# Which engine issues six small DRAM writes: the row maxima of an audio tower layer, from SyncE to ScalarE

## The chip, the cores and the metric

The kernel runs on all 8 cores of one Trainium2 chip. Two cores share one of the four sequences: both compute the first two blocks for the whole sequence, and each computes the last block for half of its query rows. No core talks to another. The metric is the device time in microseconds of the slowest core, from one launch; lower is better. The clock of TensorE (PE) was granted at or near its full level of 2.4 GHz on every core throughout.

## The reference, cut to what matters

```python
h = tok(x)                       # x: 4 sequences of 750 (749 leave) by 192: gated convolution block
h = h + attn(layernorm(h))       # 12 heads of 16, causal
h = h + ffn(layernorm(h))        # 3 experts, each an attention with 64 features, gated by the top 2
# attn:
att = einsum('bhqd,bhkd->bhqk', q, k) / sqrt(16)
att = where(causal, att, -inf)
att = softmax(att)               # the row maximum is taken off ahead of the exponential
y = einsum('bhqk,bhkd->bhqd', att, v)
```

The change is in `attn`: in how the row maxima of the scores reach the second pass over the scores.

## The kernel before, in words

**Tiling.** The 750 positions are two halves (`u` = 0, 1) of three tiles of 125. The 12 heads are three groups (`g`) of four. The queries and keys are split into bf16 parts, stacked in DRAM (`pw` writes them, `ld` loads the stacks back into `qs` and `ks`), so that a product of 96 rows has f32 accuracy.

**Two passes over the scores.** The first pass (`s1`, L670 and L672) puts queries on the PSUM rows, and VectorE (DVE) takes each row's maximum (L1104, L1106). The second pass (`s2`, L688) puts keys on the rows, so a query's maximum has to lie along the columns: it is two more rows of `qs` (98 rows in place of 96), against rows of -1 in `ks`. ScalarE (ACT) then takes the exponential out of PSUM into `pt` (L881), POOL masks the diagonal (L1344), and PE multiplies with the values (`pv`, L707).

**How the maxima get there.** For each group and half, in four steps: `ms` splits the maxima in two bf16 parts (DVE); `mt` transposes the 24 columns (4 heads, 3 tiles, 2 parts) on PE (L677), and ACT copies the result, 24 rows by 125 in bf16, from PSUM to `mrow` (L914); `md` writes `mrow` to `rowsd` in DRAM (L551) and, when the write has landed (semaphore `rows_w`), reads it back as two long rows of `qs` (L553). The two DMAs are issued by SyncE (SP). `s2` of this group and half waits for the read (`rows_r`). There are six such sets, called here by group and half: in the order of `mt` they are (0,0), (2,0), (1,0), (0,1), (1,1), (2,1).

**Order.** All work stands in one list, `ORDER`, merged from lanes by a string written by hand. Every engine goes through this list from its start and issues what is its own; within an engine nothing overtakes. SP's own items are `pw`, `ld`, `md` and the output's stores. Around the change its order is: the loads `ld` for half 1 of groups 0 and 1, `md` of (0,0), of (1,0), of (2,0), the stack writes `pw` of the third part, `md` of (0,1), `ld` of group 2, `md` of (1,1), `md` of (2,1), the stores. PSUM is a ring of six banks: an `s1`, `s2` or `mt` starts when the step that had its banks before is done (`OLD`), for `s2` that is the exponential on ACT, for `s1` the reduction on DVE, for `mt` ACT's copy. Warm-up matmuls (`WARMERS`, L605), whose result nobody reads, stand ahead of some steps.

The semaphore of a step is reached by `done(...)`: `finished["mt"]` counts ACT's copies.

Of the kernel before, what the change touches and what calls it, by code (L numbers as in the profile page):

```python
# [20 lines left out]
ACT = mybir.ActivationFunctionType  # L21
# [8 lines left out]
P, NT = 125, 6  # L30
TT = 3
# [4 lines left out]
HG, NG = 4, 3  # L36
# [258 lines left out]
def audio_tower(nc, xt, w96, w128, cols, rows, out):  # L295
    with ExitStack() as ctx:
# [38 lines left out]
        mrow = sb("mrow", [2 * HG * TT, NG, 2, P], BF16)  # L335
# [62 lines left out]
        rowsd = nc.dram_tensor("rowsd", [NG, 2, 2 * HG * TT, P], BF16, kind="Internal").ap()  # L398
# [8 lines left out]
        finished = {k: sem(f"done_{k}") for k in KINDS}  # L407
# [11 lines left out]
        rows_w = [[sem(f"rows_w{g}{u}") for u in HALVES] for g in range(NG)]  # L419
# [16 lines left out]
        def done(*key):  # L436
            return finished[kind(key)], COUNT[key] * (TT if key[0] in DONE_BY_TILE else 1)
# [15 lines left out]
        def ring(key):  # L453
            a = BANK * FIRST[key]
            return ps[:, a:a + BANK * banks_of(key)]
# [38 lines left out]
        @block.sync  # L494
        def _(sp):
            sp.dma_start(xT[:, :, 0:XCUT], xt[:, :, 0:XCUT]).then_inc(x_in[0], 16)
            sp.dma_start(gated(W3, 0), gated(w128, 0)).then_inc(w3_in[0], 16)
            sp.dma_start(xT[:, :, XCUT:T], xt[:, :, XCUT:T]).then_inc(x_in[1], 16)
            for n in range(1, MI):
                sp.dma_start(gated(W3, n), gated(w128, n)).then_inc(w3_in[n], 16)  # L500
            sp.dma_start(W3[:, :, O_OUT:W128], w128[:, :, O_OUT:W128]).then_inc(wo_in, 16)
            sp.dma_start(W[:, :, O_QK:O_PROJ], w96[:, :, O_QK:O_PROJ]).then_inc(wq_in, 16)
            sp.dma_start(R[:, :], rows).then_inc(r_in, 16)
            sp.dma_start(W[:, :, O_PROJ:O_WP], w96[:, :, O_PROJ:O_WP]).then_inc(wf_in, 16)
            for o in (0, HD):
                for p, e, k, p0, n in WP_ROWS:
                    sp.dma_start(Wp[o + p:o + p + n, e, :], w96[p0:p0 + n, k, O_WP:W96]).then_inc(wp_in, 16)
            for key in ORDER:
                what = key[0]
                if what == "kz":  # L510

                    sp.wait_ge(*done("kz"))
                    sp.dma_start(ks[STACK:STACK + 2].rearrange("p u h c -> p (u h) c"),
                                 minus[:, :].unsqueeze(1).to_broadcast([2, 2 * H, HTP])).then_inc(minus_in, 16)
                elif what == "pw":

                    _, n, u = key
                    sp.wait_ge(*done("kz"))
                    for part, written in enumerate((halfway("qk", n, u), halfway("sp", n, u), done("sp", n, u))):
                        sp.wait_ge(*written)  # L520
                        for block in BLOCKS:
                            tile, p0, side, _, heads = block
                            if tile != n or (side and not part):
                                continue
                            own = parts[p0:p0 + DH * heads, u, tile]
                            if side:
                                a, z_ = ((0, 2), (2, 3))[part - 1]
                                sp.dma_start(stackd[block][u, a:z_].rearrange("r p t -> p r t"), own[:, a:z_]
                                             ).then_inc(stack_w[block][part - 1], 16)
                            else:  # L530
                                r0, count = RUNS[part]
                                src = own[:, part:part + 1].to_broadcast([DH * heads, count, HTP])
                                sp.dma_start(stackd[block][u, r0:r0 + count].rearrange("r p t -> p r t"), src
                                             ).then_inc(stack_w[block][part], 16)
                elif what == "ld":

                    _, n, u = key
                    for block in sorted(SENT[n], key=lambda b: b[2]):
                        _, _, side, h0, heads = block
                        for n_read, (r0, count) in enumerate(RUNS[::-1] if side else ((0, len(QPARTS)),)):  # L540
                            if n_read == 0 or count == 3:
                                for landed in stack_w[block][:1] if side and n_read == 0 else stack_w[block]:
                                    sp.wait_ge(landed, 16 * (u + 1))
                            sp.dma_start((qs, ks)[side][DH * r0:DH * (r0 + count), u, h0:h0 + heads].rearrange("p h t -> p (h t)"),
                                         stackd[block][u, 0:count].rearrange("r (i h) t -> (r i) (h t)", h=heads)
                                         ).then_inc(stack_r[n][u], 16)
                elif what == "md":

                    _, g, u = key
                    sp.wait_ge(*done("mt", g, u))  # L550
                    sp.dma_start(rowsd[g, u], mrow[:, g, u, :]).then_inc(rows_w[g][u], 16)  # L551
                    sp.wait_ge(rows_w[g][u], 16)
                    sp.dma_start(qs[STACK:STACK + 2, u, HG * g:HG * (g + 1), 0:HALF],  # L553
                                 rowsd[g, u].rearrange("(a h t) c -> a h (t c)", a=2, h=HG)).then_inc(rows_r[g][u], 16)
                elif what == "st":

                    for j in (0, 2):
                        sp.wait_ge(*tile_of(done("p2", ADDED[-1]), j))
                        sp.dma_start(out[:, j], res[:, j, :]).then_inc(stored, 16)
                    sp.wait_ge(stored, 16 * TT)  # L560
# [228 lines left out]
        def _(act):  # L789
# [10 lines left out]
            for key in ORDER:  # L800
                what = key[0]
                ins = None
                if what == "cv":

                    _, k, u = key
# [5 lines left out]
                    ins = nc.scalar.activation(cv[:, k, half(u)], d[:, 1:1 + HALF], ACT.Identity,  # L811
                                               scale=Cc[:, w + 1:w + 2], bias=Cc[:, w + TAPS:w + TAPS + 1])
                    if k in CONV_BY_POOL:
# [3 lines left out]
                        for n, t in enumerate(OUTER):  # L817
                            a, z_ = tap_range(u, t)
                            ins = nc.scalar.activation(scaled[:, n, a:z_], d[:, t + a:t + z_], ACT.Copy, scale=Cc[:, w + t:w + t + 1])  # L819
                    ins.then_inc(half_done[kind(key)], 1)  # L820
                    ins = None
                elif what == "th":

                    _, k, u = key
# [4 lines left out]
                    ins = nc.scalar.activation(th[:, n % 2, :], cv[:, k, half(u)], ACT.Tanh, scale=0.5)  # L829
# [5 lines left out]
                elif what == "hs":  # L835

                    _, k, u = key
# [9 lines left out]
                elif what == "y":  # L847
                    u = key[1]
                    act.wait_ge(*full(*key))
                    ins = nc.scalar.activation(y[:, tiles(u), :], three(ring(key), D), ACT.Copy, scale=1 / 16)  # L850
                elif what in ("nt", "ot", "n2"):
                    u = key[1]
                    dst = {"nt": nT, "ot": yT, "n2": nT2}[what]
                    act.wait_ge(*full(*key))
                    ins = nc.scalar.activation(dst[:, :, half(u)], pair(ring(key), KH), ACT.Copy)  # L855
                elif what == "qk":

                    _, n, u = key
# [4 lines left out]
                elif what == "sp":  # L863

                    _, n, u = key
# [3 lines left out]
                elif what == "s2":  # L869
                    _, g, u, i, h = key  # L870
# [5 lines left out]
                    if h == 0 and n >= PSLOTS:  # L876
# [4 lines left out]
                    ins = nc.scalar.activation(  # L881
                        heads_pt[:, n % PSLOTS, h:h + heads, a:HALF],
                        ring(key)[0:P, :].rearrange("p (h c) -> p h c", h=heads)[:, :, 0:HALF - a],
                        ACT.Exp, scale=DH ** -0.5)
                elif what == "ya":
                    _, g, u = key
# [5 lines left out]
                    ins = nc.scalar.activation(ysb[:, n % 2, :], acc[:, o:o + HALF], ACT.Copy)  # L892
                elif what == "fk":

                    _, e, u = key
# [7 lines left out]
                    ins = nc.scalar.activation(fq[:, e, 1 + HALF * u:1 + HALF * u + n], d[0:HD, 0:n], ACT.Identity, bias=bias[0:HD])  # L903
                elif what == "v":
                    u = key[1]
                    act.wait_ge(ones, 2)
                    act.wait_ge(*full(*key))
                    for t in range(TT):
                        ins = nc.scalar.activation(vaug[:, TT * u + t, :, 0:DH], ring(key)[0:P, 256 * t:256 * t + D].rearrange(
                            "p (h c) -> p h c", c=DH), ACT.Copy)  # L910
                elif what == "mt":
                    _, g, u = key
                    act.wait_ge(*full(*key))
                    ins = nc.scalar.activation(mrow[:, g, u, :], ring(key)[0:2 * HG * TT, 0:P], ACT.Copy)  # L914
                elif what == "vg":

                    u = key[1]
# [3 lines left out]
                    for t in range(TT):  # L921
                        ins = nc.scalar.activation(v2[:, TT * u + t, :, 0:HD], ring(key)[0:P, 256 * t:256 * t + D].rearrange(
                            "p (h c) -> p h c", c=HD), ACT.Copy)
# [7 lines left out]
                elif what == "qh":  # L931
# [4 lines left out]
                    ins = nc.scalar.activation(qa[0:HD, e, :, 0:P], src, ACT.Copy, scale=HD ** -0.5)  # L936
# [512 lines left out]
```

## Time and profile before

| | |
|---|---|
| median of 3 runs | 194.47 us (193.82 to 195.18) |
| the profiled execution's own time | 192.85 us |
| its span, slowest core (core 5) | 191.1 us |
| spans of the eight cores | 186.8 to 191.1 us |
| busy, core 5 | PE 92%, DVE 61%, ACT 50%, POOL 32% of the span |
| SP waiting for `mrow` / for a landed write of it | 22.5 us / 15.7 us in total |

A row of a timeline gives the start in us from the span's start, the duration in us, the engine (with a q: its queue, where DMAs are issued), the line, the operation, what it writes and reads, how many were merged, and in brackets the idle time before it and what ended that. A row of the chain gives the start, the duration, the engine and line. A row of a source line gives the shortest, the median and the longest duration in ns and the first and last start in us.

### The profile page before, as it was taken

The page shows a single profiled execution, that of the slowest core. Times are in us where ns is not written, and L with a number is a line of the kernel's source. Part 1 is how long each engine was busy: PE and PEld are TensorE (multiplying, and loading weights), DVE is VectorE, ACT ScalarE, POOL GpSimd, SP SyncE. Part 2 cuts the span into 40 slices and gives each one's busy share as a digit, 9 for nine tenths or more (in the row PEclk, how much of TensorE's full clock was granted, in tenths as well). Part 3 has the DMA queues.
Part 4 walks back from the last instruction along what each step waited for, and adds up shares of the span by engine and source line. Part 5 has one row for each costly group of instructions (what it writes and reads, how often), then busy time and mean ns, then how long its engine had stood idle before and what let it go on. Part 6 is the DMA issues. An engine that isn't in the chain of part 4 may idle for free.

```text
span 191.1 us, 3356 instructions; the slowest of 8 cores (186.8 to 191.1 us)
## 1 busy us (share of the span) xinstructions
PE 176.4 (92%) x1174; PEld 113.0 (59%) x1174; DVE 116.7 (61%) x252; ACT 95.6 (50%) x177; POOL 61.3 (32%) x90
## 2 busy tenths in 40 slices
PE   7999999899999797997899999999999989999990
PEld 2455697799594364752445557443435836757890
DVE  4159985088369746950787879765011452999852
ACT  3056674222451023040267653679895586989730
POOL 5009486611501933050033300061603055093000
PEclk9999999999999999999999999999999999999998
DMA  4999310000069989564021310000000000000001
GB/s 107 197 269 202 116 32 0 0 2 3 0 147 94 175 194 158 59 153 91 6 67 32 85 40 3 3 0 5 1 3 0 2 0 2 0 3 0 3 0 60
DMA packets 8958, 11.06 MB, mean 58 GB/s; under 512 B 1242, under 2 KB 7665, under 8 KB 8942
## 3 DMA queue, kind: packets, MB, share of 16 engines
q1 hardware_dynamic: 8460, 10.44, 27.0%
q10 hardware_dynamic: 482, 0.41, 1.0%
q8 instruction: 10, 0.16, 0.4%
q14 instruction: 6, 0.05, 0.1%
HBM read 7.87 MB, written 2.94 MB: 57 GB/s over the span
## 4 chain that ended last, share of the span: by engine, by line
PE 57%; DMA 13%; DVE 12%; ACT 9%; issue 4%; SPq 2%; POOL 1%; DVEq 0%; ACTq 0%
PE ps L636 10%; PE ps L707 8%; PE ps L567 8%; PE ps L688 7%; PE ps L670 5%; PE ps L605 4%; DMA ks<-stack11d 4%; DMA stack11d<-parts 4%; PE ps L576 4%; DMA ks<-stack21d 3%; PE ps L598 3%; DMA stack20d<-parts 3%; ACT pt L881 2%; PE ps L770 2%; DVE m L1106 2%
## 5 line engine op out<-in xcount | busy, mean ns | idle before, releaser
L881 ACT ACTIVATE pt<-ps 125x750 f32<-125x750 f32 (+2 forms) x42 | 31.7, 796 | 15.7 <-PE ps L688 15.4
L605 PE MATMUL ps<-warm 128*128 128x512 bf16 x130 | 30.2, 379 | 0.0
L670 PE MATMUL ps<-ks,qs 96*128 96x375 bf16 (+2 forms) x108 | 21.4, 288 | 4.3 <-DMA ks<-stack11d 2.6
L1344 POOL TENSOR_SCALAR_AFFINE_SELECT pt<-pt 125x500 f32<-125x500 f32 x18 | 11.2, 634 | 40.1 <-ACT pt L881 40.1
L1104 DVE TENSOR_REDUCE m<-ps 125x1 f32<-125x625 f32 (+1 forms) x24 | 20.3, 870 | 5.5 <-PE ps L672 5.4
L1106 DVE TENSOR_REDUCE m<-ps 125x2 f32<-125x750 f32 (+3 forms) x18 | 17.8, 1020 | 8.8 <-PE ps L672 8.8
L605 PEld LDWEIGHTS ps<-warm 128*128 128x128 bf16 x130 | 12.5, 98 | 13.8 <-issue 0.4
L688 PE MATMUL ps<-qs,ks 98*128 98x375 bf16 (+2 forms) x108 | 19.3, 289 | 1.0 <-DVE m L1104 0.4
L636 PE MATMUL ps<-hs,ws 128*128 128x376 f32 x108 | 19.0, 335 | 0.1
L636 PEld LDWEIGHTS ps<-hs,ws 128*128 128x128 f32 x108 | 18.5, 188 | 0.6 <-issue 0.6
L707 PE MATMUL ps<-pt,vaug 125*32 125x375 f32 (+2 forms) x216 | 17.8, 418 | 0.1
L567 PE MATMUL ps<-nT,W 96*128 96x375 f32 x48 | 16.6, 484 | 1.0 <-ACT nT L855 1.0
L670 PEld LDWEIGHTS ps<-ks,qs 96*128 96x128 bf16 x108 | 8.9, 98 | 12.1 <-issue 6.1
L688 PEld LDWEIGHTS ps<-qs,ks 98*128 98x128 bf16 x108 | 8.0, 98 | 10.5 <-ACT pt L881 4.6
L672 PE MATMUL ps<-mask_q,idb 125*128 125x125 bf16 x72 | 14.2, 219 | 0.0
L567 PEld LDWEIGHTS ps<-nT,W 96*128 96x128 f32 x48 | 8.6, 189 | 6.5 <-issue 1.1
L1291 POOL TENSOR_TENSOR cv<-cv,scaled 128x375 f32<-128x375 f32 (+2 forms) x6 | 6.6, 1098 | 11.6 <-ACT scaled L819 11.3
L1121 DVE RECIPROCAL rl<-ps 125x12 f32<-125x12 f32 x6 | 1.4, 230 | 13.6 <-PE ps L715 13.6
L1325 POOL TENSOR_TENSOR rs<-va,expo 125x3 f32<-125x3 f32 x4 | 3.4, 856 | 19.4 <-DVE va L995 19.4
L845 ACT ACTIVATE tg<-ps 128x750 f32<-128x750 f32 x6 | 4.8, 802 | 8.9 <-PE ps L636 8.9
L1028 DVE SCALAR_TENSOR_TENSOR cv<-ps,Cc,cv 128x375 f32<-128x375 f32 (+2 forms) x12 | 7.2, 606 | 3.1 <-ACT cv L811 2.8
L576 PE MATMUL ps<-W,nT 96*125 96x192 f32 (+1 forms) x48 | 9.0, 340 | 0.0
(162 smaller groups left out, 305.0 us busy)
## 6 DMA issues: line engine op xcount, KB each, us to landing
W<-w_dram SPq DMA_DIRECT2D x3, 384.0 KB, 8.9
qs<-stack00d SPq DMA_DIRECT2D x2, 567.0 KB, 5.7
R<-rows_dram SPq DMA_DIRECT2D x1, 626.5 KB
W<-w_dram SPq DMA_DIRECT2D x1, 600.0 KB, 17.2
stack00d<-parts SPq DMA_DIRECT2D x2, 283.5 KB, 7.0
qs<-stack20d SPq DMA_DIRECT2D x2, 283.5 KB, 3.7
ks<-stack11d SPq DMA_DIRECT2D x2, 283.5 KB, 6.9
W<-w_dram SPq DMA_DIRECT2D x1, 432.0 KB, 11.6
```

The source lines that it names most:

```text
L567: mm = nc.tensor.matmul(d[0:m, 0:z_ - a], W[:, k, o:o + m], src[:, k, a:z_], start=(k == 0), stop=(k == NK - 1))
L576: mm = nc.tensor.matmul(d[0:P, step * t:step * t + width], src[:, k, P * (first + t):P * (first + t + 1)], w[k], start=(k == 0), stop=(k = ...
L605: nc.tensor.matmul(acc[:, 0:BANK], warm[:, 0:128], warm[:, :], start=True, stop=True)
L636: mm = nc.tensor.matmul(d[:, BANK * s:BANK * s + FCUT], gated(wsum[a], n)[:, k, 128 * s:128 * (s + 1)], hsum[b][:, k, u], start=(k == a == ...
L670: nc.tensor.matmul(d[0:WL, c + HALF * v:c + HALF * v + n], q, ks[0:STACK, v, HG * g + h + k, 0:n], start=True, stop=(v < u))
L672: mm = nc.tensor.matmul(d[0:WL, c + P * i:c + P * (i + 1)], idb[0:P, 0:WL], mask_q[:, :], start=False, stop=True)
L688: mm = nc.tensor.matmul(d[0:WL, c:c + HALF - a], stationary(ks, HG * g + h + k, i), qs[:, u, HG * g + h + k, a:HALF], start=True, stop=True)
L707: mm = nc.tensor.matmul(acc[VS * h:VS * (h + 1), o + c:o + HALF], vaug[:, i, HG * g + h, :], heads_pt[:, slot, h, c:HALF], start=(i == 0), ...
L881: ins = nc.scalar.activation(heads_pt[:, n % PSLOTS, h:h + heads, a:HALF], ring(key)[0:P, :].rearrange("p (h c) -> p h c", h=heads)[:, :, ...
L1104: ins = nc.vector.tensor_reduce(dst, ring(key)[0:P, C1:C1 + z0], AX.X, ALU.max)
L1106: ins = nc.vector.tensor_reduce(dst, ring(key)[0:P, :].rearrange("p (h c) -> p h c", h=heads)[:, :, 0:z0], AX.X, ALU.max)
L1344: ins = nc.gpsimd.affine_select(out=diag, in_=diag, compare_op=ALU.is_ge, fill=0.0, base=0, pattern=[[0, HG], [1, P]], channel_multiplier=-1)
```

## The change

The write of `mrow` to DRAM is taken out of SP's `md` and put on ACT's queue: behind its copy ACT now waits for the copy's own semaphore and issues the DMA. The read back, and the wait for the landed write, stay with SP. Nothing else changes: same sizes, same semaphores, same order.

```diff
@@ sync
                 elif what == "md":
                     _, g, u = key
-                    sp.wait_ge(*done("mt", g, u))
-                    sp.dma_start(rowsd[g, u], mrow[:, g, u, :]).then_inc(rows_w[g][u], 16)
                     sp.wait_ge(rows_w[g][u], 16)
                     sp.dma_start(qs[STACK:STACK + 2, u, HG * g:HG * (g + 1), 0:HALF],
                                  rowsd[g, u].rearrange("(a h t) c -> a h (t c)", a=2, h=HG)).then_inc(rows_r[g][u], 16)
@@ scalar
                 elif what == "mt":
                     _, g, u = key
                     act.wait_ge(*full(*key))
-                    ins = nc.scalar.activation(mrow[:, g, u, :], ring(key)[0:2 * HG * TT, 0:P], ACT.Copy)
+                    nc.scalar.activation(mrow[:, g, u, :], ring(key)[0:2 * HG * TT, 0:P], ACT.Copy).then_inc(finished["mt"], 1)
+                    act.wait_ge(*done(*key))
+                    act.dma_start(rowsd[g, u], mrow[:, g, u, :]).then_inc(rows_w[g][u], 16)
```

## Rows read from the trace of the kernel before

**Rows 1.** Spans by core: from the first to the last instruction, granted clock.
```profile
core 5: 191.1 us, clock 0.997
```
**Rows 2.** Chain that ended last, core 5: start us, us, what.
```profile
120.04 0.81 ACT pt L881
120.89 0.44 PE ps L670 x2
...
130.57 1.13 PE ps L688 x6
```
**Rows 3.** SP's timeline, core 5: writes L551 and reads L553 of the maxima.
```profile
83.95 0.30 SPq L551 DMA_DIRECT2D rowsd<-mrow  x1
91.10 0.68 SPq L553 DMA_DIRECT2D qs<-rowsd  x1
...
120.01 0.30 SPq L551 DMA_DIRECT2D rowsd<-mrow  x1
121.36 0.64 SPq L553 DMA_DIRECT2D qs<-rowsd  x1
129.63 0.30 SPq L551 DMA_DIRECT2D rowsd<-mrow  x1
132.67 0.61 SPq L553 DMA_DIRECT2D qs<-rowsd  x1
```
**Rows 4.** PE's timeline, core 5: restart, first use of (0,0), first use of (2,1).
```profile
91.06 0.38 PE L670 MATMUL ps<-ks,qs 96*128 96x375 bf16 x2 [1.55 <-DMA ks<-stack11d]
...
93.86 0.48 PE L688 MATMUL ps<-qs,ks 98*128 98x375 bf16 x2
...
135.77 0.81 PE L688 MATMUL ps<-qs,ks 98*128 98x375 bf16 x4
```
**Rows 5.** Timeline of core 7: read of (0,0), PE's restart, first use.
```profile
85.49 0.68 SPq L553 DMA_DIRECT2D qs<-rowsd  x1
...
86.70 0.38 PE L670 MATMUL ps<-ks,qs 96*128 96x375 bf16 x2
...
89.51 0.48 PE L688 MATMUL ps<-qs,ks 98*128 98x375 bf16 x2
```
**Rows 6.** ACT's timeline, core 5: copies L914, each with ACT's next instruction.
```profile
83.68 0.25 ACT L914 ACTIVATE mrow<-ps 24x125 bf16<-24x125 f32 x1
84.45 0.52 ACT L867 ACTIVATE parts<-rest 128x375 bf16<-128x375 f32 x1 [0.53 <-DVE rest L1088]
...
103.79 0.27 ACT L914 ACTIVATE mrow<-ps 24x125 bf16<-24x125 f32 x1
104.66 0.80 ACT L881 ACTIVATE pt<-ps 125x750 f32<-125x750 f32 x1 [0.60 <-PE ps L688]
...
119.72 0.27 ACT L914 ACTIVATE mrow<-ps 24x125 bf16<-24x125 f32 x1 [0.51 <-PE ps L677]
120.04 1.48 ACT L881 ACTIVATE pt<-ps 125x750 f32<-125x750 f32 x2
...
129.34 0.26 ACT L914 ACTIVATE mrow<-ps 24x125 bf16<-24x125 f32 x1
129.68 4.41 ACT L881 ACTIVATE pt<-ps 125x750 f32<-125x750 f32 x6
```
**Rows 7.** DMA issues by source line, core 5: what the issuing queue spends on each.
```profile
L551 SPq DMA_DIRECT2D rowsd<-mrow x6: 295/298/469, 84.0 to 129.6; - x6
...
L559 SPq DMA_DIRECT2D out_dram<-h x2: 268/272/277, 186.7 to 187.4; - x2
...
L971 ACTq DMA_DIRECT2D out_dram<-h x1: 517/517/517, 187.1 to 187.1; - x1
...
L796 ACTq DMA_DIRECT2D W<-w_dram x1: 690/690/690, 0.8 to 0.8; - x1
```
**Rows 8.** DMA queues of core 5: packets, MB, share of 16 engines' span.
```profile
q1 hardware_dynamic: 8460, 10.44, 27.0%
q10 hardware_dynamic: 482, 0.41, 1.0%
```

## The prediction

> **What bounds the kernel now.** I read the spans of the cores first. The time is that of the slowest core, core 5, with a span of 191.1 us [rows 1]; the clock is granted nearly in full on all eight, so the cores differ by something else. Then the chain that ended last, in order of time. In the attention stretch, from about 91 to 147 us, it runs along PE with short excursions to ACT and DVE; two places of it lie where the change acts: at 120.04 us PE waits for an exponential of ACT and goes on at 120.89, and at 130.57 it goes on with six products of the second pass [rows 2]. What the reader is to see is that no piece of this chain is a write or a read of the maxima. Then SP's timeline, for the DMAs that are moved: a write of the maxima takes from 1.35 us (120.01 to 121.36) to 7.15 us (83.95 to 91.10) until SP issues the read behind it, and the last one 3.04 us (129.63 to 132.67) [rows 3]. So there is long waiting on SP, and the question is whether anybody waits for SP. Last, ACT's timeline around its six copies, to see what stands right behind each, because that is what the new instruction will push back [rows 6].
>
> **Part 1, what is taken from SP.** Six waits and six issues of about 0.30 us [rows 7]. SP has nothing else to do at these times: it waits for the copy before the issue and for the landing behind it. Their removal gives nothing in itself. What it can give is an earlier write, where SP was busy or its queue was full, and so an earlier read. (0,0) is the one place of weight: its write goes out at 83.95 behind the loads of the stacks on SP's queue, and the read is issued at 91.10 [rows 3], 0.04 us behind the moment at which PE restarts on the last of those loads [rows 4]. On ACT's queue the write no longer stands behind the loads. But the read, still SP's, does: it can be issued from about 85.3 us (83.95 + 1.35), and then waits in the same queue for the same loads.
>
> Does an earlier read matter? Core 7 answers that. There the read is issued at 85.49, 1.21 us ahead of PE's restart at 86.70, and the first use starts at 89.51, 2.81 us behind the restart [rows 5]. On core 5 the read is 0.04 us behind the restart, so 1.25 us later in relation, and the first use is at 93.86, 2.80 us behind the restart [rows 4]. The distance is the same, so the read isn't what the first use waits for; reductions on DVE and warm-up matmuls fill those 2.8 us. Gain: 0. For (2,1) the read is issued at 132.67 [rows 3] and used at 135.77 [rows 4], 3.10 us later; a read needs no more than the 2.76 us from 91.10 to 93.86, as the one of (0,0) shows [rows 3, 4], so here too it is not late. Of the others SP merely stops waiting: (2,0), which today stands behind the read of (1,0) on SP, is written as soon as its copy is done, but used last of the three. Gain: 0.
>
> **Part 2, what is added to ACT.** Behind each copy a wait for the copy itself, and one DMA issue. ACT can't start its next instruction until the issue is over. The wait is cheap: SP, which waits for the same semaphore, starts 0.02 us behind the copy's end (83.68 + 0.25 = 83.93, SP at 83.95) [rows 3, 6]. I take 0.03 us. The issue itself doesn't exist on ACT in this trace, so I bound it. From below, the same write on SP: 0.30 us. From above, the dearest issue that ACT makes: 0.69 us, of a large load at the start. Between them is the one pair of like shape on both: a store of the output costs 0.27 us on SP and 0.52 on ACT [rows 7], 0.25 us more. Carrying that difference over, 0.30 + 0.25 = 0.55 us. I take 0.55 because it is the nearest row: the same direction (to DRAM), ACT, and late in the kernel. With the wait each addition is 0.58 us, counted from the copy's end. The gap that ACT has today before a following exponential (0.05 to 0.08 us) hardly shrinks, so some 0.56 us is what an exposed one moves.
>
> Where is it exposed? [rows 6] for all four lines that follow:
> - (0,0): copy ends 83.93, new end 84.51; the next instruction starts at 84.45. A delay of at most 0.1 us to a split of the keys, which is used long after. PE has warm-up matmuls and then a wait for loads until 91.06 [rows 4]. Cover: complete. (2,0) and (1,0), whose rows aren't shown, have idle ACT behind them for longer than any issue of [rows 7] lasts, and cost nothing.
> - (0,1): copy ends 104.06, new end 104.64; the next exponential starts at 104.66, because it waits for PE. Cover just suffices: 0. At 0.69 us it would cost 0.12.
> - (1,1): copy ends 119.99, next exponential at 120.04, on the chain [rows 2]. Exposed: 0.56 us. PE waits for this exponential now, so all of it is passed on.
> - (2,1): copy ends 129.60, the next exponential at 129.68 is the first of six without a gap. The products at 130.57 [rows 2] take over PSUM banks that these free. Exposed: 0.56 us.
>
> Nothing gives the delay back afterwards: PE works in order, and every later wait in this stretch is for work that PE itself released. Sum: 2 x 0.56 = 1.1 us, with bounds of 2 x 0.31 = 0.6 and 2 x 0.70 + 0.12 = 1.5.
>
> **Part 3, the writes among the loads.** The writes of (0,0) and (2,0) now run beside the loads for which PE waits 1.55 us at 91.06 [rows 4]. The price, from what SP's queue did in all: 10.44 MB in 8460 packets took 27.0% of 191.1 us on all 16 engines, 51.6 us [rows 1, 8]. Two writes are 12 KB (24 x 125 x 2 bytes each, the form in [rows 6]) and, at a packet for each of 24 rows, 48 packets: 0.06 us by bytes, 0.29 by packets. I take 0.1. From below it is nothing.
>
> **The sum.** 1.1 + 0.1 = +1.2 us. The profiled execution would go from 192.85 to 194.05 us. Its time is 1.6 us under the median of the runs shown; the additions don't depend on that, so the forecast is 194.47 + 1.2 = 195.7 us.
>
> **Rivals.**
> *The issue is cheap or finds cover.* If ACT issues this write as quickly as SP, and the second one is taken up in the pipelining of the exponentials, the sum is 0 to 0.6 us: 194.5 to 195.1. For it: 0.30 us is the measured price of this very DMA. Against it: the pair of like shape, 0.27 and 0.52 [rows 7].
> *Faster: the first read was late after all.* The three runs shown are above the profiled execution, so loads may land later there than in the trace. A write stuck behind them makes the read late; freed, it doesn't. Price: the writes outside the loads differ by 3.04 - 1.35 = 1.69 us [rows 3]; a read later by that would keep PE waiting for at most 1.69 us, and this would come back. Net 1.2 - 1.7 = -0.5: 194.0 us. It decides from the point where the read lands later than 2.80 us behind PE's restart. Against it: the same 2.80 and 2.81 us on two cores with reads 1.25 us apart [rows 4, 5]. The Trainium skill, "DMA: Bandwidth & Descriptors", section on queues, rings and completion order, has each DMA engine go round between the queue rows packet by packet; by that rule the write does get past the loads. That ACT has a row of its own the trace shows, as q10 with 0.41 MB [rows 8]; that the engines alternate, no row here shows.
> *Slower by more: the loads stand still for the writes.* If each write holds up the loads for all of its 1.35 us [rows 3], PE's restart on core 5 moves by up to 2.7 us, which on this core has no slack (it already waits 1.55 us [rows 4]): 1.1 + 2.7 = 3.8 us, 198.3; half of that gives 196.9. It decides from the first tenth of a microsecond on a core where the loads come last. Against it: the size, 12 KB.
>
> **How the numbers follow.** Forecast (two exposed issues, 195.1 to 196.3): 0.53. Cheap or covered: 0.22. Faster: 0.10. Slower by more: 0.15. To leave out no more than 2 in 10 the range reaches from 194.0, the faster case's time, to 197.2, a little above half the price of the slower one. A change of 1% (1.9 us) is about what a measurement of this kernel can tell from none. Above 196.4 lie most of the slower case and a little of the forecast's upper end, where issues cost 0.69 us: 0.20. Under 192.5 lies only a tail of the faster case: 0.05. Within: 0.75.
>
> **What would show it.** In the changed kernel ACT's queue has six issues behind L914's copies, of about 0.55 us; the exponentials behind (1,1) and (2,1) start some 0.6 us behind their copies and not 0.05; the one behind (0,1) still starts about 0.6 us behind its copy's end, and waits for PE. SP's first read is issued at about 85 to 86 us, and PE's first use of it is still 2.8 us behind the restart. I am wrong if that distance shrinks, if the issues are near 0.3 us, if PE makes good the 0.56 us further on, or if the loads land later than before by more than they vary between cores.

## The result and the profile after

The changed kernel takes 195.52 us (median of 7 runs, 195.19 to 196.51), the kernel before on the same chip 194.51 (7 runs). The ratio is 1.0067 with a 95% interval of 1.0034 to 1.0100: +1.0 us, a small loss. Two of the runs before (197.21 and 197.23 us) count as slow, over 1.5% above its fastest, and the ratio leaves them out; the profiled execution of the last experiment below counts as slow too, but its clock is full in the stretch that is read there. The profiled execution of the changed kernel took 195.19 us; its slowest core is core 1. Between the two edits all line numbers are 2 lower (the copy is L912, the exponentials L879, PE's products L668 and L686); the new DMA is L914, and behind it the numbers are those of before.

Spans (core, span, granted clock), to read against [rows 1]:

```profile
core 1: 193.5 us, clock 1.000
```

The slowest span is 2.4 us longer, but that isn't the price of the change. PE's timeline of that core shows its restart on the last load of the stacks, the first use of (0,0) and the first use of (2,1), as in [rows 4]:

```profile
92.38 0.37 PE L668 MATMUL ps<-ks,qs 96*128 96x375 bf16 x2
...
95.17 0.48 PE L686 MATMUL ps<-qs,ks 98*128 98x375 bf16 x2
...
137.81 0.81 PE L686 MATMUL ps<-qs,ks 98*128 98x375 bf16 x4
```

The restart itself comes 1.32 us later than in [rows 4]. Two of the moved writes run beside the loads that it waits for, so it is not out of the change's reach; whether they delay it is taken up with the first experiment. But it moves by more than that from execution to execution and from core to core (86.70 on core 7 before [rows 5], 94.76 on one core of an experiment below whose writes are all SP's). So I measure from the restart to the end of the span, from unrounded times: 101.09 us here, 100.08 on core 5 before. This stretch hardly varies: 100.08 to 100.30 us on the eight cores before (median 100.18), 101.07 to 101.16 on the eight after (median 101.11). The difference of the medians, 0.93 us, agrees with the 1.0 us of the timed runs. All later comparisons use this stretch, and "from restart to end" means it.

ACT's timeline of core 1 shows where it goes. Each copy L912 now has its issue L914 behind it; the answers to [rows 6]:

```profile
86.50 0.25 ACT L912 ACTIVATE mrow<-ps 24x125 bf16<-24x125 f32 x1
86.78 0.53 ACTq L914 DMA_DIRECT2D rowsd<-mrow  x1
...
105.11 0.27 ACT L912 ACTIVATE mrow<-ps 24x125 bf16<-24x125 f32 x1
105.41 0.30 ACTq L914 DMA_DIRECT2D rowsd<-mrow  x1
105.98 0.80 ACT L879 ACTIVATE pt<-ps 125x750 f32<-125x750 f32 x1 [0.60 <-PE ps L686]
...
121.04 0.26 ACT L912 ACTIVATE mrow<-ps 24x125 bf16<-24x125 f32 x1 [0.51 <-PE ps L675]
121.33 0.30 ACTq L914 DMA_DIRECT2D rowsd<-mrow  x1
121.73 1.48 ACT L879 ACTIVATE pt<-ps 125x750 f32<-125x750 f32 x2 [0.43 <-PE ps L686]
...
131.03 0.26 ACT L912 ACTIVATE mrow<-ps 24x125 bf16<-24x125 f32 x1
131.32 0.30 ACTq L914 DMA_DIRECT2D rowsd<-mrow  x1
131.72 4.41 ACT L879 ACTIVATE pt<-ps 125x750 f32<-125x750 f32 x6 [0.43 <-PE ps L686]
```

Behind (0,1) the gap between the copy's end and the exponential is 0.60 us as before: PE ends it, the issue lies inside. Behind (1,1) and (2,1) it is 0.43 us, where [rows 6] have 0.05 and 0.08. The bracket names PE there too, but PE had long been done; what was late is ACT's own issue. Counted from the restart, the exponential behind (1,1) starts 0.37 us later than before (121.73 - 92.38 against 120.04 - 91.06), the one behind (2,1) 0.72 us, so 0.35 more. PE takes this over: its use of (2,1) is 137.81 - 92.38 = 45.43 us behind the restart, before 135.77 - 91.06 = 44.71, also 0.72 later.

On these two cores that leaves 1.01 - 0.72 = 0.29 us. ACT's timeline has one more place where the two kernels part, in the tail: the first copy of keys into `ka` behind the last norm. The row of before (core 5), then that of after (core 1):

```profile
159.19 0.57 ACT L900 ACTIVATE ka<-ps,Cc 64x375 fp32r<-64x375 f32 x1 [1.68 <-PE ps L567]
```

```profile
161.51 0.57 ACT L898 ACTIVATE ka<-ps,Cc 64x375 fp32r<-64x375 f32 x1 [1.96 <-PE ps L565]
```

ACT idles 0.28 us longer ahead of it, while PE's rows up to there keep their distance. So the rows of these two cores show three steps, 0.37, 0.35 and 0.28, where two were forecast. Their sum is 1.00 us, and on every core ACT's store of the output comes 0.93 to 1.01 us later than before, counted from the restart. The medians differ by less because on cores 0, 2, 4 and 6 the stretch behind the start of that store is 0.06 to 0.14 us shorter than before; no run tests why.

The issues by line, the answers to [rows 7], core 1 (shortest, median, longest in ns; first and last start):

```profile
L914 ACTq DMA_DIRECT2D rowsd<-mrow x6: 296/296/532, 86.8 to 131.3; - x6
L551 SPq DMA_DIRECT2D qs<-rowsd x6: 588/637/672, 92.4 to 134.1; - x6
```

```profile
L971 ACTq DMA_DIRECT2D out_dram<-h x1: 275/275/275, 189.4 to 189.4; - x1
```

The new issue costs 0.30 us, and only the first of the six 0.53 (0.57 on the even cores). The last row holds the surprise: ACT's store of the output, 0.52 us in [rows 7] and unchanged in the code, now takes 0.28. The queues of core 1, against [rows 8]: 216 packets, 36 for each write, went from q1 to q10.

```profile
q1 hardware_dynamic: 8244, 10.41, 26.6%
q10 hardware_dynamic: 698, 0.44, 1.1%
```

Last, the early read. SP's and PE's timelines of core 5 after: the first read of the maxima, and PE's restart.

```profile
88.96 0.67 SPq L551 DMA_DIRECT2D qs<-rowsd  x1
```

```profile
89.54 0.38 PE L668 MATMUL ps<-ks,qs 96*128 96x375 bf16 x2
```

On this core the write of (0,0) is issued by ACT at 84.15 us, and SP still waits 4.8 us for it; on core 1 it is issued at 86.78 and the read at 92.42, 5.6 us later. The trace's semaphore events put the write's landing 0.1 us behind that of the last load (88.94 and 88.83 on core 5), and 0.1 to 0.2 us behind it on all cores. In this execution ACT's own queue did not let the write land ahead of the loads; further down, one core of the kernel after with six instructions more shows that it can. The DMA queues of core 5 in the 2.3 us behind the issue, and then in the next 1.9 us (packets, MB, share of 16 engines):

```profile
q1 hardware_dynamic: 89, 0.35, 93.9%
...
q1 hardware_dynamic: 65, 0.25, 54.6%
q10 hardware_dynamic: 72, 0.01, 5.7%
```

No packet of q10 runs in the first 2.3 us; then the 72 of both early writes, (0,0) and (2,0), run between q1's last 65. With no loads about, at 118.50 us on the same core, the first packet runs 0.8 us behind the issue, so some 1.5 us of the late start belong to this place. The Trainium skill, "DMA: Bandwidth & Descriptors", section on queues, rings and completion order, says that the increment of a DMA's semaphore lands only when every earlier write of that DMA engine has, across its queues; the landing times agree. The rule that the prediction took from the same section, that the engines go round between the queues, agrees with the second of these stretches alone. Whether the order of the increments or the late start of the packets decides here, no run separates.

### The profile page after: what moved, and what is told of

It is laid out like the page before. It is cut to its first block, busy times and chain, and to the rows that moved or that the text cites. A ratio compares the mean times of both kernels' runs of the same rounds, so it can differ in the third digit from the quotient of the medians.

```text
span 193.5 us, 3356 instructions; the slowest of 8 cores (188.3 to 193.5 us)
## 1 busy us (share of the span) xinstructions
PE 176.3 (91%) x1174; PEld 113.1 (58%) x1174; DVE 116.8 (60%) x252; ACT 95.6 (49%) x177; POOL 61.3 (32%) x90
## 4 chain that ended last, share of the span: by engine, by line
PE 61%; DMA 11%; DVE 11%; ACT 8%; issue 3%; SPq 2%; POOL 1%; ACTq 0%; DVEq 0%
PE ps L634 10%; PE ps L705 8%; PE ps L565 7%; PE ps L603 7%; PE ps L686 7%; PE ps L668 6%; DMA stack11d<-parts 5%; PE ps L574 5%; DMA ks<-stack11d 3%; PE ps L596 3%; ACT pt L879 2%; PE ps L768 2%; DMA stack20d<-parts 2%; DVE mf L1223 2%; PE ps L757 1%
## 5 line engine op out<-in xcount | busy, mean ns | idle before, releaser
L879 ACT ACTIVATE pt<-ps 125x750 f32<-125x750 f32 (+2 forms) x42 | 31.7, 796 | 16.4 <-PE ps L686 16.3
L668 PE MATMUL ps<-ks,qs 96*128 96x375 bf16 (+2 forms) x108 | 21.4, 288 | 6.1 <-DMA ks<-stack21d 2.8
L686 PE MATMUL ps<-qs,ks 98*128 98x375 bf16 (+2 forms) x108 | 19.2, 289 | 1.4 <-issue 0.6
L668 PEld LDWEIGHTS ps<-ks,qs 96*128 96x128 bf16 x108 | 8.9, 98 | 14.0 <-issue 9.0
L686 PEld LDWEIGHTS ps<-qs,ks 98*128 98x128 bf16 x108 | 8.1, 98 | 10.8 <-ACT pt L879 4.6
```

The lines of the kernel that those rows point to most:

```text
L668: nc.tensor.matmul(d[0:WL, c + HALF * v:c + HALF * v + n], q, ks[0:STACK, v, HG * g + h + k, 0:n], start=True, stop=(v < u))
L686: mm = nc.tensor.matmul(d[0:WL, c:c + HALF - a], stationary(ks, HG * g + h + k, i), qs[:, u, HG * g + h + k, a:HALF], start=True, stop=True)
L879: ins = nc.scalar.activation(heads_pt[:, n % PSLOTS, h:h + heads, a:HALF], ring(key)[0:P, :].rearrange("p (h c) -> p h c", h=heads)[:, :, ...
```

## The experiments

The theory at this point: the loss is made of the issues that stand between a copy and an exponential for which PE waits. The rivals: the early writes disturb the loads; the waits cost and not the issues; ACT loses an issue's time wherever the issue stands; and, for the third step, that it follows from the later exponentials or from the DMAs, and not from where the instruction stands in ACT's stream. Times from restart to end are medians over eight cores.

| kernel | ACT instructions | from restart to end, us | ratio to before |
|---|---|---|---|
| before | 249 | 100.18 | |
| after | 255 | 101.11 | 1.0067 [1.0034, 1.0100] |
| late writes on SP | 253 | 100.14 | 1.0037 [0.9997, 1.0077] |
| late writes alone on ACT | 251 | 101.10 | 1.0069 [1.0033, 1.0105] |
| late writes twice | 257 | 101.71 to 104.21 | 1.0070 [1.0022, 1.0118] |
| waits without issues | 252 | 100.28 | one time: 194.98, before 194.88 |
| before, 6 instructions more | 255 | 100.46 | one time: 194.55, before 194.43 |
| before, 12 more | 261 | 100.14 | one time: 196.6, before 194.43 |
| after, issue of (1,1) later | 255 | 100.76 | 1.0029 [0.9990, 1.0068] |
| after, 6 instructions more | 261 | 100.84 | 1.0011 [0.9968, 1.0053] |
| issues behind the exponential | 261 | 100.11 | 0.9975 [0.9934, 1.0016] |

The timed ratios alone couldn't sort these kernels: the intervals are 0.7 to 1.0% wide, a step is 0.28 to 0.37 us, under 0.2%. One row shows it best: 196.6 us for a kernel whose stretch is as short as before's, because its slowest core restarted at 94.76 us. On that core the granted clock was 0.50 from 72 to 74 us, ahead of everything that differs between these kernels; such falls between 68 and 80 us stand in some cores of all the profiled executions but that of before, whose timed runs have lower mean clocks on some cores too (down to 0.98 in fast ones), and are a part of what the whole time varies by.

**Only four of the writes on ACT; those of (1,1) and (2,1) back on SP.** In the copy's branch:

```diff
+if (g, u) not in ((1, 1), (2, 1)):
     act.wait_ge(*done(*key))
     act.dma_start(rowsd[g, u], mrow[:, g, u, :]).then_inc(rows_w[g][u], 16)
@@ sync: SP waits for the copy and writes these two, as before
```

> The writes of (1,1) and (2,1) go back to SyncE, the other four stay with ScalarE. Measure: the time from PE's restart (its first product on the last stack loads, ahead of which PE waits for them) to the end of the span; it is 100.0 to 100.3 us on the eight cores of the kernel before and 101.1 to 101.2 on those of the changed kernel. Theory (the loss is two issues that stand between ScalarE's copy and an exponential that PE waits for, 0.35 to 0.37 us each, and a third step of 0.27 us on ScalarE at line 900 of before): the two steps are gone, 100.2 us, or 100.4 if the third step stays; time 0.99 to 1.003 of before. Rival (writes that run beside the stack loads cost the time): the two early writes are still ScalarE's, so the loss stays in full, 1.007 of before, and shows ahead of the restart and not behind it. Rival (any issue on ScalarE costs its 0.3 us wherever it stands): 4 of 6 stay, 100.8 us.

From restart to end 100.14 us, no step on ACT. The early writes on ACT's queue, beside the loads, cost nothing in this stretch. Ahead of it, the time from the last load's issue to its landing is 6.13 us in the mean of the cores of the kernel after, before 6.12; the mean restart is at 90.2 us after, at 89.0 before, and at 91.1 in a kernel whose writes are all SP's (twelve more instructions, below). So the rival of the disturbed loads, as a loss of 1.3 us or more, falls. A cost of 0.1 us would not be seen: single cores lie between 4.5 and 7.8 us before, and the interval of the timed ratio reaches to 1.0077.

**The reverse: only (1,1) and (2,1) on ACT.**

```diff
+if (g, u) in ((1, 1), (2, 1)):
     act.wait_ge(*done(*key))
     act.dma_start(rowsd[g, u], mrow[:, g, u, :]).then_inc(rows_w[g][u], 16)
@@ sync: SP writes the other four
```

> Only the writes of (1,1) and (2,1) are ScalarE's, the other four are SyncE's as before. Theory (two exposed issues): the gap between ScalarE's copy and the exponential behind it is 0.4 us at both places and not 0.05 to 0.08, and the time from PE's restart to the end is 100.9 us (100.2 and two steps of 0.35), with 101.1 if the third step of 0.27 us at line 900 appears too; 1.003 to 1.007 of before. Rival (writes beside the stack loads): as before, 100.2 us and 1.000.

101.10 us: two issues alone make the whole loss, but not in the same parts. ACT's timeline, core 2, at (1,1) and (2,1):

```profile
121.58 0.57 ACTq L919 DMA_DIRECT2D rowsd<-mrow  x1
122.25 1.48 ACT L882 ACTIVATE pt<-ps 125x750 f32<-125x750 f32 x2 [0.70 <-PE ps L689]
...
131.85 0.30 ACTq L919 DMA_DIRECT2D rowsd<-mrow  x1
132.24 4.41 ACT L882 ACTIVATE pt<-ps 125x750 f32<-125x750 f32 x6 [0.43 <-PE ps L689]
```

The write of (1,1) is now ACT's first write to DRAM, and it is the one that takes 0.57 us; the step there is 0.64, the second 0.35. The third step is absent. That the total equals that of after is chance: 0.27 more at the first issue, 0.28 less in the tail.

**Each late write issued twice**, the second into a buffer that nobody reads.

```diff
 act.dma_start(rowsd[g, u], mrow[:, g, u, :]).then_inc(rows_w[g][u], 16)
+if (g, u) in ((1, 1), (2, 1)):
+    act.dma_start(spared[g], mrow[:, g, u, :]).then_inc(spare_w, 16)
```

> The changed kernel with the suspected cost doubled: at (1,1) and (2,1) ScalarE issues the write a second time, to DRAM that nobody reads (the end waits for both). Theory (the price of an exposed issue is its time on ScalarE's queue): each exponential starts 0.30 us later than in the changed kernel, gap 0.73 us in place of 0.43, and 101.1 becomes 101.7 us from the restart to the end. Rival (the price is the wait for the copy, with the issue itself beside it): gap stays near 0.45 us and 101.1 stays.

ACT's timeline, core 3, at (2,1):

```profile
131.39 0.30 ACTq L917 DMA_DIRECT2D rowsd<-mrow  x1
131.72 0.44 ACTq L919 DMA_DIRECT2D spared<-mrow  x1
132.26 4.41 ACT L882 ACTIVATE pt<-ps 125x750 f32<-125x750 f32 x6 [0.90 <-PE ps L689]
```

The gap is 0.90 us, 0.47 more than after (0.42 on the even cores): this second write takes ACT's queue 0.38 to 0.44 us and not 0.30. Twice that on top of two single issues without the third step (100.84 below) is 101.78, and three cores show 101.71 to 101.81; ACT's idle time ahead of `ka` is 1.68 there. The other five took 102.8 to 104.2 us, which the theory did not foresee. On all five the granted clock fell, on three of them (2, 5 and 7) behind (2,1). PE of core 5 in stretches of 2 us (busy, instructions, granted clock, DMA):

```profile
130.00:132.00 2.00, 1.05 (x8) 1.00 0.03 6
132.00:134.00 2.00, 1.84 (x10) 0.66 0.06 15
134.00:136.00 2.00, 2.00 (x14) 0.50 0.00 0
136.00:138.00 2.00, 2.00 (x24) 0.99 0.00 0
```

PE waits 1.11 us for the late exponentials, and then the grant falls to 0.50, the level of 1.2 GHz, and is back some 3 us later. On cores 3, 4 and 6 a wait of 1.05 to 1.11 us at the same place left the clock at 1.00. In the kernel after, the wait there is 0.64 us and the clock stays at 1.00. Core 0 had such a fall right behind the restart, for which PE had waited 2.39 us. On core 1 one issue of the second write took 1.32 us, PE waited 1.97 us behind (1,1), and the clock was at 0.50 from 126 to 128 us; why that issue took so long, no run shows.

**The waits without the issues.** ACT waits for its own copy at all six places; SP writes.

```diff
     act.wait_ge(*done(*key))
-    act.dma_start(rowsd[g, u], mrow[:, g, u, :]).then_inc(rows_w[g][u], 16)
@@ sync: SP waits for the copy and writes, as before
```

> SyncE issues all six writes as before; ScalarE only waits behind each copy until the copy is done. Theory (the issue is the price): the gap between copy and exponential at (1,1) and (2,1) goes from 0.05 and 0.08 us to at most 0.15, 100.2 to 100.4 us from the restart to the end. Rival (the wait is the price): the gap is 0.3 to 0.4 us without any issue, 100.9 us.

100.28 us. On core 4 the exponentials start 0.11 and 0.12 us behind the copies' ends, before 0.06 and 0.07 on the same core: a wait costs about 0.05 us, the issue the rest of the 0.36.

**Six instructions more on ACT in the kernel before**, as many as the change adds, and no DMA: 12 waits on counts reached long ago (`reached` stands for six such pairs of a semaphore and its count), behind the copy of (2,0).

```diff
+if (g, u) == (2, 0):
+    for n in range(12):
+        act.wait_ge(*reached[n % 6])
```

> The kernel before, with SyncE issuing every write; behind ScalarE's copy of (2,0) stand 12 waits on counts reached long before, which make 6 instructions more on ScalarE: 255, as in the kernel after, against 249. ScalarE issues no DMA. Theory (the third step of the kernel after, 0.27 us at the accumulation of keys that starts the tail, depends on where that instruction stands in ScalarE's stream): ScalarE's idle time ahead of it is 1.95 us and not 1.68, and from PE's restart to the span's end it is 100.45 us and not 100.18; no steps behind the copies of (1,1) and (2,1). Rival (the third step comes from the DMAs that ScalarE issues or from the later start of its exponentials): 1.68 us, 100.2 us.

ACT's timeline, core 6:

```profile
160.78 0.57 ACT L900 ACTIVATE ka<-ps,Cc 64x375 fp32r<-64x375 f32 x1 [1.97 <-PE ps L567]
```

The 0.28 us are there, at the same instruction, with every write issued by SP. From restart to end 100.46 us. The rival falls: the third step needs neither a DMA on ACT nor later exponentials.

**Twelve more**, by the same lines with 24 waits.

> As the kernel with 6 such instructions, but with 12 of them. Theory of the place in the stream: the 0.27 us lie somewhere else (at another instruction of ScalarE, perhaps where nobody waits for it) or are larger at the same one; from restart to end between 100.2 and 100.7 us. Rival (neither place nor number matters): the same as the kernel before, 100.2 us and 1.68 us of idle time.

100.14 us, and 1.68 us of idle time again: it is not the number of instructions as such that costs. What is left is which instruction stands at a certain place in the stream; that is argued, not shown. A view of the DMA queues hints at the place. The last 8 KB packet of the instruction queue q14 starts at 162.20 us on core 1 after, 0.1 us behind the second copy into `ka`; at 161.47 on core 5 before, some instructions further on; and with twelve more at 158.13 on core 3, in an earlier group of such copies. It moves with the number of instructions on ACT: in all eleven kernels, on every core, it starts while ACT is at its 185th to 190th instruction of the trace. The rows, in stretches of 1 us (after, core 1, from 161.4) and of 2 us (twelve more, core 3, from 157):

```profile
q14 instruction: 1, 0.01, 3.2%
```

```profile
q14 instruction: 1, 0.01, 1.0%
```

That this fetch is ACT's, and that it has to do with the step, no row says. The packet itself can't be what holds the copy: on core 1 after it starts 0.69 us behind the start of the copy that comes late (161.51). The Trainium skill, "Runtime: NRT & Kernel Launch", section on the mechanics of instruction fetch, has each engine's instructions brought in blocks by a DMA of its own while it runs, and calls the cost of crossing a block's border mostly hidden; if this is such a border, it is not hidden here, with 0.28 us on the path.

**The kernel after with the issue of (1,1) moved** behind the second exponential that follows.

```diff
+if key == ("s2", 0, 1, 2, 2):          # exponentials' branch
+    ins.then_inc(finished[kind(key)], 1)
+    ins = None
+    act.wait_ge(*done("mt", 1, 1))
+    act.dma_start(rowsd[1, 1], mrow[:, 1, 1, :]).then_inc(rows_w[1][1], 16)
```

> The kernel after, with one issue moved: that of (1,1) stands not behind its copy, but behind the last exponential of the second pass over u = 1 that follows it, where ScalarE is idle for about 1.1 us. Theory (what costs is an issue between a copy and an exponential for which PE waits): the step of 0.37 us behind the copy of (1,1) goes, that behind (2,1) stays at 0.35; from restart to end 100.5 us, or 100.8 where the third step stays; ratio to the kernel before 1.002 to 1.004. The read of (1,1) comes about 2 us later and is still in time for its use. Rival (ScalarE loses the time of an issue wherever it stands): 101.1 us as after. Rival (the read becomes late): a wait of PE at the first use of (1,1), and more than 101.1 us.

100.76 us: one step gone, the other (0.36) and the third still there. ACT's timeline, core 4:

```profile
121.96 0.26 ACT L917 ACTIVATE mrow<-ps 24x125 bf16<-24x125 f32 x1 [0.51 <-PE ps L675]
122.28 0.80 ACT L879 ACTIVATE pt<-ps 125x750 f32<-125x750 f32 x1
122.94 0.29 ACTq L887 DMA_DIRECT2D rowsd<-mrow  x1
122.98 0.79 ACT L879 ACTIVATE pt<-ps 125x750 f32<-125x750 f32 x1
```

The issue stands behind the second exponential in the program, and yet it starts at 122.94, ahead of that exponential's start at 122.98, while the first still runs. So the issue was free not because ACT was idle, as I had expected, but because ACT's queue issues while an activation that was handed over earlier waits or runs.

**The kernel after with six instructions more**, by the lines above behind the issue of (2,0).

> The kernel after, all six writes issued by ScalarE, with 12 satisfied waits (6 instructions) more behind the issue of (2,0): 261 instructions on ScalarE. Theory (the third step of the kernel after is a matter of the place in ScalarE's stream, which 6 instructions move away and 12 instead of 6 over the kernel before have been seen to move): the two steps of 0.37 and 0.35 us behind (1,1) and (2,1) stay, the third goes, ScalarE's idle time ahead of the accumulation of keys is back at about 1.68 us, and from PE's restart to the span's end it is 100.85 us; ratio to the kernel before 1.003 to 1.006, though the kernel does more than the one after. Rival (the third step follows from the DMAs that ScalarE issues): 101.1 us or more.

ACT's timeline, core 4:

```profile
162.02 0.57 ACT L898 ACTIVATE ka<-ps,Cc 64x375 fp32r<-64x375 f32 x1 [1.68 <-PE ps L565]
```

100.84 us: the third step goes, by adding work, and the two issues remain, 100.84 - 100.18 = 0.66 us.

The same core shows the early read that the prediction had in mind: ACT's write of (0,0), SP's read, PE's restart and first use.

```profile
86.94 0.57 ACTq L914 DMA_DIRECT2D rowsd<-mrow  x1
...
92.03 0.67 SPq L551 DMA_DIRECT2D qs<-rowsd  x1
...
93.16 0.38 PE L668 MATMUL ps<-ks,qs 96*128 96x375 bf16 x2 [0.67 <-DMA ks<-stack11d]
...
95.96 0.48 PE L686 MATMUL ps<-qs,ks 98*128 98x375 bf16 x2
```

The write is issued 0.25 us behind the issue of the last load (86.69), and yet it lands 1.01 us ahead of it, by the semaphore events (92.01 and 93.02). The read is issued 1.13 us ahead of the restart, and the first use is 2.80 us behind the restart as ever. In the five kernels other than the one after in which ACT issues this write (40 cores, this one among them), it lands ahead of the last load on 17, mostly where it was issued before that load or at about the same time.

**Both late issues behind the one exponential that follows the copy**, with the six instructions more: the same work as in the last kernel, two issues in another place.

```diff
-    act.wait_ge(*done(*key))
-    act.dma_start(rowsd[g, u], mrow[:, g, u, :]).then_inc(rows_w[g][u], 16)
+    if u and g:
+        pending.append(key)
+    else:
+        act.wait_ge(*done(*key))
+        act.dma_start(rowsd[g, u], mrow[:, g, u, :]).then_inc(rows_w[g][u], 16)
@@ the exponentials' branch, behind the activation
+if pending:
+    ins.then_inc(finished[kind(key)], 1)
+    ins = None
+    _, g, u = pending.pop()
+    act.wait_ge(*done("mt", g, u))
+    act.dma_start(rowsd[g, u], mrow[:, g, u, :]).then_inc(rows_w[g][u], 16)
```

> All six writes issued by ScalarE, as in the kernel after, with the 6 instructions more behind (2,0); but the issues of (1,1) and (2,1) stand behind the one exponential that follows the copy, and not between the two. Theory (in the kernel with the issue of (1,1) moved, that issue started 0.04 us before the next exponential did, while the one before still ran: an issue is done beside a running activation, and costs time only where it, or the wait for the copy, keeps the next activation from being handed over): both steps of 0.36 us go, the first exponential starts 0.05 to 0.1 us behind the copy, the second one runs on without a gap, and from PE's restart to the span's end it is 100.2 us as before the change; ratio to the kernel before 0.998 to 1.004. Rival (ScalarE loses the time of an issue wherever it stands among back-to-back exponentials, and the one of (1,1) was covered by an idle ScalarE only): the step comes one exponential later, at (2,1) at least, and it is 100.5 us.

ACT's timeline, core 4:

```profile
118.92 0.26 ACT L920 ACTIVATE mrow<-ps 24x125 bf16<-24x125 f32 x1 [0.51 <-PE ps L675]
119.24 0.80 ACT L881 ACTIVATE pt<-ps 125x750 f32<-125x750 f32 x1
119.25 0.30 ACTq L890 DMA_DIRECT2D rowsd<-mrow  x1
119.93 0.79 ACT L881 ACTIVATE pt<-ps 125x750 f32<-125x750 f32 x1
...
128.54 0.26 ACT L920 ACTIVATE mrow<-ps 24x125 bf16<-24x125 f32 x1
128.88 0.80 ACT L881 ACTIVATE pt<-ps 125x750 f32<-125x750 f32 x1
128.88 0.30 ACTq L890 DMA_DIRECT2D rowsd<-mrow  x1
129.57 3.71 ACT L881 ACTIVATE pt<-ps 125x750 f32<-125x750 f32 x5
```

Each issue runs beside the exponential ahead of it in the program, and the next one follows without a gap, at (2,1) too, where five stand back to back. From restart to end 100.11 us: the whole loss is gone with all six issues on ACT. It does not beat the kernel before by anything that was measured (0.9975, interval up to 1.0016); SP's free time, once more, is worth nothing.

## Why the prediction came out as it did

The forecast was +1.2 us and the measured difference +1.0; the mechanism, two exposed issues on ACT's in-order stream that nothing gives back, was right. The terms were not all of the right size, and one was missing.

- **Where the bound lies, and that SP's relief is worth nothing:** right. From the restart to the first use of (0,0) it is 2.79 us on core 1 after, 2.80 and 2.81 before; the kernel with the issues hidden gives 100.11 us to before's 100.18.
- **"The read can be issued from about 85.3 us":** wrong. It was issued when the loads had landed, as before. (On the core shown with six instructions more it was issued 1.13 us ahead of the restart, and gained nothing.) The 1.35 us that the step took for the write's way is what a write takes on idle engines (121.33 to 122.69 on core 1 after), not behind loads on the same engines. It cost the sum nothing, since no read was late.
- **Which places are covered:** right. The gaps behind (0,0) and (0,1) are those of before within 0.12 us, and the exposed two are the ones named.
- **The price of an issue:** the mis-sized term. I took 0.55 us and it is 0.30, the duration of the same write on SP. With the wait, an exposed one moves 0.35 to 0.37 us and not 0.56, the two together 0.66 to 0.73 and not 1.1. The error is in the anchor. I read 0.52 against 0.27 us in [rows 7] as the difference between ACT and SP, but that store was ACT's only write to DRAM in the whole kernel. Wherever an earlier write stands on ACT's queue, the store costs 0.28 us and that earlier write carries the 0.53 to 0.61; in the three experiments without writes on ACT the store still takes 0.52 to 0.55. The surcharge belongs to the first write, not to the engine. The prediction's own sign of being wrong, issues near 0.3 us, was met; the rival of the cheap issue had the price right, but not its sum (0.72 us for the two steps, above its 0.6), as it let the second one be taken up, and it was not.
- **The writes among the loads, 0.1 us:** not seen (6.12 and 6.13 us; the kernel with only the early writes on ACT has no loss in the stretch), and too small to be seen ahead of the restart. The two writes are 72 packets and not 48.
- **The missing term:** the sum had no other place, and the 0.28 us in the tail were not foreseen. Six more instructions on ACT bring them: the kernel before with six instructions of idle waits shows the same 0.28. Why, the runs leave open. That the total came out so near is luck: 0.4 too much for the issues, 0.1 too much for the loads, 0.28 left out.

## What to carry to other kernels

In these runs a DMA issue on ACT was free beside an activation that was handed over ahead of it, and cost its full length where it first had to wait for the activation just before it: put one more activation between the copy and the issue of its result. An issue's price is read from a row that isn't the first of its kind on that engine. Where a change of some tenths of a microsecond is judged, measure a stretch that starts behind the transfers that vary, and test whether the mere number of added instructions does the same.

## What the runs showed of the hardware that was not expected

- ACT's first write to DRAM takes 0.52 to 0.61 us to issue, whichever write is first; the later ones take 0.27 to 0.31, but for two single ones of 0.39 and 0.48 and those right behind another write (0.38 to 0.44, once 1.32). Whether being first of its direction or being first after a long time makes the price, no run separates.
- An issue of ACT starts while an earlier activation runs: 119.25 us beside an exponential from 119.24 to 120.04.
- In the kernel before, six added instructions without any work cost 0.28 us, twelve nothing.
- A write of 6 KB on ACT's queue, issued behind the loads on SP's, landed 0.1 to 0.2 us behind the last of them on all cores of the kernel after, 4.2 to 6.6 us after its issue (about 1.3 us with idle engines), but 1.01 us ahead of it on core 4 of the kernel after with six instructions more.
- A wait of PE of 1.05 to 1.11 us was followed by half the granted clock on three cores (2, 5 and 7), and by no fall on cores 3, 4 and 6; nor did one follow the 1.55 us that PE waits for the loads on core 5 before [rows 4].
